# Reordering squares, head sums, norms and the x normalisation inside the steps of the first attention stage

## The edit

On ACT, `squares` of items 1, 2 and 5 go from the end of their steps to right behind the `exps` (item 5 behind `copy_kqT(n, 3)`). On DVE, `out_stats(b-1, 1)` and `unit_norm(n, 1)` go ahead of the two `maximum`, `head_sums` of items 1 and 2 ahead of `copy_pT`, and `norm(n+1)` from step 2 to step 6. On POOL, `head_norms` of items 1 and 2 go between the two `scale` of their step, and `add_beta_o` from step 3 to step 6. No instruction is added, left out or resized.

```diff
 # POOL step
                 if g + 1 < STEP_N:
                     scale(g + 1, 0)
+                if n < B and m == 2:
+                    head_norms(n, 1)
+                if n < B and m == 3:
+                    head_norms(n, 2)
+                if g + 1 < STEP_N:
                     scale(g + 1, 1)
                 if n + 1 < B and m == 0:
                     rstd(n + 1)
                 if b and m == 2:
                     out_rstd_a(b - 1)
-                if n < B and m == 2:
-                    head_norms(n, 1)
-                if n < B and m == 3:
-                    head_norms(n, 2)
-                if m == 3:
+                if m == 6:
                     add_beta_o(b)
 # DVE step
                     mask_of(n)
+                if b and m == 2:
+                    out_stats(b - 1, 1)
+                if n < B and m == 3:
+                    unit_norm(n, 1)
                 if g + 1 < STEP_N:
                     maximum(g + 1, 0)
                     maximum(g + 1, 1)
...
                     head_sums(n, 0)
-                if b and m == 2:
-                    out_stats(b - 1, 1)
-                if n < B and m == 3:
-                    unit_norm(n, 1)
...
                     recip_sum(g + 1, 1)
+                if n < B and m == 2:
+                    head_sums(n, 1)
+                if n < B and m == 3:
+                    head_sums(n, 2)
                 copy_pT(g)
...
-                if n < B and m == 2:
-                    head_sums(n, 1)
-                if n + 1 < B and m == 2:
+                if n + 1 < B and m == 6:
                     norm(n + 1)
-                if n < B and m == 3:
-                    head_sums(n, 2)
 # ACT step
                     if m == 2:
+                        squares(n, 1)
                         copy_kqT(n, 0)
                     if m == 3:
+                        squares(n, 2)
                         copy_kqT(n, 1)
                     if m == 5:
                         copy_kqT(n, 3)
+                        squares(n, 5)
...
                 copy_pT(g)
                 if g and m % 2 == 0:
                     copy_oT((g - 1) // NT)
-                if n < B:
-                    if m == 2:
-                        squares(n, 1)
-                    if m == 3:
-                        squares(n, 2)
-                    if m == 5:
-                        squares(n, 5)
```

## The program it belongs to

```python
# _L0_xattn_ref(ctx_1024, _layernorm(x), mask, ...)
x = layer_norm(x, ln_x_w, ln_x_b)
latents = layer_norm(latents, ln_l_w, ln_l_b)
q = latents @ Wq
kv = jnp.concatenate([x, latents], axis=1) @ Wkv
k, v = jnp.split(kv, 2, axis=-1)
q = l2norm(q) * q_scale            # per head of 64
k = l2norm(k) * k_scale
sim = jnp.einsum('bhid,bhjd->bhij', q, k) * SCALE
attn = jax.nn.softmax(jnp.where(full_mask, sim, max_neg), axis=-1)
out = jnp.einsum('bhij,bhjd->bhid', attn, v)
return layer_norm(out @ Wo, ln_o_w, ln_o_b)
```

## Where the time went without the edit

| what | before |
|---|---|
| median of the runs | 851.53 us |
| profiled execution: time / span | 849.43 us / 847.4 us |
| mean granted TensorE clock (share of full) | 0.917 |
| TensorE (PE) busy | 706.5 us, 83% |
| VectorE (DVE) busy | 480.1 us, 57% |
| ScalarE (ACT) busy | 358.0 us, 42% |
| GpSimd (POOL) busy | 342.7 us, 40% |
| POOL power of -1/2 (L1313), 48 times | 80.1 us, 1669 ns each |
| chain that ended last: PE / DVE / POOL | 60% / 17% / 9% |

### Profiler output for the unedited kernel

The page is one execution under the profiler, slowest core; times in us unless marked ns, Lnnn a source line. Parts: engine busy times, 40 slices in busy tenths (PEclk is TensorE's granted clock), DMA queues, the critical chain, the costliest instruction groups (busy, mean ns, idle before and its releaser), DMA issues.

```text
span 847.4 us, 11344 instructions
## 1 busy us (share of the span) xinstructions
PE 706.5 (83%) x3532; PEld 445.3 (53%) x3532; DVE 480.1 (57%) x1323; ACT 358.0 (42%) x934; POOL 342.7 (40%) x600
## 2 busy tenths in 40 slices
PE   1888989989899898999985699998777876853698
PEld 1444545545555455554553477776444444742476
DVE  2455574574656746556464456666166566546942
ACT  1455645556455564554542344553353334000123
POOL 4546455463555545635432456554233243100000
PEclk9999999999999999999999799999798998555699
DMA  8800000000000000000000000011000000000002
GB/s 285 275 2 1 1 0 1 1 1 2 0 2 0 1 1 1 0 2 1 1 1 0 1 2 1 2 57 44 1 0 1 1 0 1 1 0 0 0 1 100
DMA packets 17801, 16.79 MB, mean 20 GB/s; under 512 B 4048, under 2 KB 16848, under 8 KB 17744
## 3 DMA queue, kind: packets, MB, share of 16 engines
q1 hardware_dynamic: 16736, 15.55, 5.7%
q10 hardware_dynamic: 1008, 0.53, 0.2%
HBM read 13.99 MB, written 2.10 MB: 19 GB/s over the span
## 4 chain that ended last, share of the span: by engine, by line
PE 60%; DVE 17%; POOL 9%; issue 8%; ACT 5%; DMA 1%; POOLq 0%; DVEq 0%; SPq 0%; ACTq 0%
PE bank L1719 10%; PE bank L1788 5%; PE bank L1806 5%; PE bank L1024 4%; PE bank L1780 4%; POOL rnorm L1313 4%; PE bank L917 3%; PE bank L1087 2%; PE bank L939 2%; PE bank L1767 2%; PE bank L1174 2%; PE bank L962 2%; PE bank L1209 2%; PE bank L1183 2%; PE bank L948 2%
## 5 line engine op out<-in xcount | busy, mean ns | idle before, releaser
L1719 PE MATMUL bank<-arena 128*128 128x512 f32 x256 | 128.7, 628 | 4.8 <-ACT arena L1572 2.6
L1313 POOL TENSOR_TENSOR rnorm<-sumsq,half 128x8 f32<-128x8 f32 x48 | 80.1, 1669 | 4.0
L1719 PEld LDWEIGHTS bank<-arena 128*128 128x128 f32 x256 | 46.4, 201 | 58.6 <-issue 50.3
L1318 POOL TENSOR_SCALAR scores<-scores,recip_a 128x512 f32<-128x512 f32 x64 | 43.9, 696 | 79.1 <-DVE recip_a L1451 77.7
L1780 PE MATMUL bank<-arena 64*128 64x512 f32 x256 | 72.4, 642 | 1.7 <-ACT arena L1588 1.0
L1606 ACT ACTIVATE scores<-scores,negmax 128x512 f32<-128x512 f32 x64 | 45.7, 714 | 60.1 <-DVE negmax L1444 60.1
L1318 POOL TENSOR_SCALAR probs<-probs,recip_a 128x512 f32<-128x512 f32 x64 | 44.6, 708 | 63.2 <-DVE recip_a L1451 62.5
L1806 PE MATMUL bank<-probsT,arena 128*64 128x256 f32 x512 | 62.9, 387 | 7.6 <-DVE h_all L1465 5.2
L1456 DVE COPY probsT<-bank 128x512 f32<-128x512 f32 x64 | 44.0, 687 | 43.5 <-PE bank L1788 43.3
L1606 ACT ACTIVATE probs<-probs,negmax 128x512 f32<-128x512 f32 x64 | 45.8, 721 | 44.3 <-DVE negmax L1444 44.3
L1444 DVE CUSTOM_DVE_ANT_0 scores<-bank,mask_row 128x512 f32<-128x512 f32 x64 | 41.5, 685 | 40.4 <-PE bank L1780 20.2
(11 more groups left out here) (215 smaller groups left out, 1482.1 us busy)
## 6 DMA issues: line engine op xcount, KB each, us to landing
head_tab<-in_head_weights SPq DMA_DIRECT2D x1, 3072.0 KB
c_all<-in_ctx SPq DMA_DIRECT2D x4, 512.0 KB, 10.2
x_all<-in_x SPq DMA_DIRECT2D x4, 512.0 KB, 10.8
head_tab<-in_L_ffn_experts SPq DMA_DIRECT2D x1, 2048.0 KB, 8.2
out<-x_all SPq DMA_DIRECT2D x8, 256.0 KB, 2.1
arena<-in_L_xattn_Wkv SPq DMA_DIRECT2D x2, 512.0 KB, 9.9
h_all<-in_L_xattn_Wq SPq DMA_DIRECT2D x1, 512.0 KB, 10.6
h_all<-in_L_xattn_Wo SPq DMA_DIRECT2D x1, 512.0 KB, 14.6
```

The lines of the kernel that those rows point to most:

```text
L1313: pool_.tensor_tensor(rnorm[:, i, :], sumsq[:, i, :], half[:, 0:HA], ALU.pow).then_inc(a_rn, 1)
L1318: pool_.tensor_scalar(tile, tile, recip_a[:, at:at + 1], 1.0, ALU.mult, ALU.mult).then_inc(a_sc, 1)
L1719: last = pe_.matmul(banks[bank][:, :], xT_a[:, k, P * t:P * t + P], w[:, k, :], start=k == 0, stop=k == ND - 1)
```

## Forecast, written ahead of the run

TensorE was taken to bound the first stage. Step 3 waits (15.1 us), output statistics waits (2.7) and clock falls (6.4) gave 24 us at most; 20 were kept, predicting 831 us, range 823 to 844.

## Measured

New time over old: 0.9598, so faster.

The changed kernel takes 815.59 us (median of 815.42 to 816.78; before, in the same measurement, 850.81). The ratio is 0.9598 with a 95% interval of 0.9576 to 0.962: 4.0% faster, about 34 us, where 20 us had been forecast and 823 us was the lower end of the range.

What follows compares the result with a forecast made beforehand.

Steps and rivals of the forecast that it cites:

- the step 3 wait bounds and closes: TensorE's step 3 wait for key item 1's unit norm closes: six batches of 2.31 us plus 1.27, 15.1 us.
- the unit norm would be well ahead of TensorE: In step 3 the unit norm should end near 277, before TensorE finishes the projection ahead of the transpose at 278.8.
- the short wait for the output statistics closes: In step 2 the values' 0.45 us wait for the output statistics closes; six of these, 2.7 us.
- That is 24 us at most: Upper bound on the gain: 15.1 us from step 3 waits, 2.7 from output statistics waits, 6.4 from clock falls.
- I keep 20, since a power between the two scalings … may cost a little: Gain cut from 24 to 20 us: the power delays the second scaling by about 1.9 us.
- the feared loss of 27 us: Second-head transposes wait 1.9 us for the delayed scaling, 14 times in steps 2 and 3 of seven batches; ends at 858 us.
- The clock as a term of its own, 1.6 us for each fall: Granted clock falls behind the step 3 wait lose about 1.6 us each; perhaps four batches, 6.4 us.

## Review

### Why the prediction was right in kind and too small in size

The main cause of the 34 us: in each of seven batches TensorE stood idle for 2.0 to 2.3 us in step 3, waiting for the unit norm of key item 1 (its multiplication on VectorE by the powers from GpSimd), and the change closes that wait; afterwards TensorE is busy for 49.28 of 49.28 us of a batch, where it had been 51.26 of 54.02. By the start times of TensorE's instructions in both traces, the wait itself gave 17.0 us, products behind it that no longer run at a fallen clock 8.6, earlier output statistics 3.0 and in the last batch 3.9, and a wait in step 5 gave 1.7.

- **That the step 3 wait bounds and closes: right.** To close wholly it needed both halves of the change, the early powers and the order on VectorE, though the first brought most of the time. With squares, head sums and powers moved alone the wait fell from 2.31 to 0.83 us and the kernel took 826.71 us against 849.78; with the order on VectorE changed alone, 2.02 us of wait were left and it took 843.73; with both, none was left and it took 822.92. Before, the power ended at 280.16 us and VectorE was released by the second maximum at 280.42: two arms, the powers and the work ahead on VectorE, of almost the same length. The Trainium skill, "PSUM — Partial Sum Buffer", section "Engine vs sequencer instructions", says that the queues of ScalarE, VectorE and GpSimd are strict FIFO (first in, first out). The trace agrees: with the powers alone early, the power was done at 266.32, and the unit norm still started at 269.36, behind the maxima.
- **That the unit norm would be well ahead of TensorE: right, but closer.** Some 1.8 us of margin were forecast (277 against 278.8); the trace has 0.49 us. Without the move of the output statistics it was 1.92 us: put ahead of the two maxima, they push the exponentials and squares behind these back, which the forecast did not count. In batch 4 the squares start 4.6 us ahead of the transposes, and 6.2 us with the statistics in their old place.
- **That the short wait for the output statistics closes: right.** Those statistics alone, put ahead of the maxima, took the kernel to 843.18 us against 849.78. This is more than the 2.7 us forecast, because **the last batch was left out of the sum**: its values (TensorE's products with the probabilities) waited 2.58 us for the same statistics, with a clock fall behind, worth 3.9 us in the trace.
- **"That is 24 us at most": the step that failed.** The sum was 15.1 us for the step 3 waits, 2.7 for the output statistics and 6.4 for clock falls, and it was no upper bound: the traces give 34.2 us. The step 3 waits gave 17.0: batch 0 was put at 1.27 us, read from a window that began inside the wait, and it was 2.31 as in five others (the last of the seven had 2.02); and closing such a wait gained 2.47 or 2.48 us, a little more than its idle time. The clock falls were counted four times at 1.6 us; the trace before has five behind step 3, and 8.6 us of slower products. The last batch, left out, gave 3.9. A wait ahead of the first value projection in step 5, for a copy on ScalarE (0.41 us in two batches, about 0.1 in two more), was put at nothing; it closed too and gave 1.7.
- **"I keep 20, since a power between the two scalings … may cost a little": wrong.** The second scaling was even later than the 1.9 us forecast: in batch 4 it started at 259.84, 3.1 us behind the end of the first (256.74), since the power first had to wait for its head sums. But it ended at 260.53, and the transposes that read its half are the second half of a group of 1.04 us that started at 261.40. TensorE waits for it in no batch, so neither the reserve nor the feared loss of 27 us came.
- **The clock as a term of its own, 1.6 us for each fall: right for TensorE, too large for the kernel alone.** The five falls behind step 3 made TensorE's products there 1.7 us slower each, by the start times. The Trainium skill, "TensorE: Matmul & The Clock Gate", section "HAM oscillation — how this bites in real kernels", prices a slow stretch by its length times one minus the ratio of the clocks; for 0.72 of the full clock over 6 us (batch 0 before) that gives an estimated 1.7 us, and TensorE's start times agree. The kernel paid less. With two spare products put into the wait of the kernel before, the falls behind step 3 vanished and 4.2 us were won, not 8.6; in that trace one other fall came in batch 0, so there were four fewer. Before, a batch with a fall took 54.0 to 54.3 us and one without 53.0. A slow batch was busy 1.4 us longer (51.26 against 49.84) but idle 0.4 us less (2.76 against 3.16): the wait in step 5 shrinks behind a fall, and comes back when the clock holds. By the start times the change earned the full 8.6 us, since it closed the step 5 wait as well.

What stays open: which of the moves on VectorE, the unit norm ahead of the maxima or the normalisation out of step 2, is needed beside the early powers; they were run together only. An estimate from the trace with the powers alone early: the two maxima took the 1.2 us from 268.14 to 269.36 ahead of the unit norm, more than the 0.83 us of wait, so the unit norm ahead of the maxima may suffice. The early squares of item 5 were not run apart from those of items 1 and 2, nor the later addition of beta apart from the order on VectorE. How many clock falls come in a run is not explained either.

### What to carry to other kernels

Where an engine near its limit waits for one small operation, look for all arms that meet there: if two end within 0.3 us of each other, shortening one alone may gain little (6.0 us here with the order on VectorE) or leave a remainder (0.83 us of wait here with the powers), and the order within the idle engines is what to change. When summing such waits, take each batch from the trace, the first and the last too, and cut windows outside the wait. A bound named "at most" should hold every wait that the same cause feeds.

### What the runs showed of the hardware that was not expected

The granted clock fell from 2.4 to 1.2 GHz behind some idle waits of TensorE and not behind others of the same length. In step 3 it fell behind five of seven waits of 2.0 to 2.3 us in the kernel before, behind four of seven when the output statistics alone were early, and behind two of seven when the order on VectorE alone was changed and the wait was 2.0 us. Behind the fourteen waits of 0.1 to 0.84 us in step 3 of two other kernels, the powers alone early and two spare products in the wait, none came. Another wait, in step 2 of batch 0, lasted 2.26 to 2.29 us in all eight traces; a fall came with it in five of them and not in three. So among kernels with waits of over 2 us the number of falls, and with it a few microseconds, can differ at the same length of wait; part of the 6 us of the VectorE order alone may be of that kind.
